# Fifteen small loads, one weight load, a low-part computation and the sums of padding pieces change place on GpSimd's queue in a windowed attention kernel

## The chip, the core and the metric

The kernel runs as one launch on 1 core of a Trainium2 chip. The metric is the device time of the launch in microseconds. Before the change the median of 2 runs is 196.64 us (195.97 to 197.3).

## The reference, cut to what matters

Two layers follow one another on x of shape (4, 16, 16, 192): a windowed attention block with an MLP, and a block-diagonal mix in a Hartley transform. The change touches the attention and the preparation of the MLP's first weight.

```
h = layernorm(x); pad 16x16 to 28x28, cut into 14x14 windows (4 per image: one whole, three mostly padding)
q, k, v = h @ qkv_w + qkv_b                      # 12 heads of 16
bias = einsum(q, Rh)[..., :, None] + einsum(q, Rw)[..., None, :]
attn = softmax(q @ k.T * 0.25 + bias);  o = attn @ v
x1 = x + o @ proj_w + proj_b
out = x1 + gelu(layernorm(x1) @ fc1_w + fc1_b) @ fc2_w + fc2_b
y = out + dht(shrink(mix(dht(out)))) / size      # second layer
```

## The kernel before, in words

Each engine runs a list written out by hand, with semaphores between them, so a wait holds up everything behind it on its engine. The 192 channels are two halves f of 96; heads 0 to 5 come from half 0, heads 6 to 11 from half 1. An early stage (to about 31 us) makes q, k, v and the products with the relative positions for half 0. Then a loop over steps n = 0 to 14, each of six slots u, runs the heads as a pipeline:

- step n computes the score blocks S of head n on TensorE (L1407 for the four whole windows, L1411 for the two edges) and VectorE takes their row maxima (L1155). VectorE splits the maxima into two parts (L1173, L1175), TensorE turns them (`max_rows`, L1472), ScalarE copies them (L924), and SyncE sends them by two DMAs into rows of the head's q operand (L572, L573);
- three steps later TensorE computes the same scores, shifted by the maxima and transposed (E, L1435), ScalarE takes the exponential (L908, L914, L915), and TensorE multiplies by the values (`values_g` L1449, and once per two heads `values_w` L1464 for the edges). In `values_w` an edge's values are three accumulating products: own keys, and two pieces of pad keys, c = 0, 1, 2;
- in steps -1 to 1 the q, k and relative products of half 1 are made between the scores of heads 0 and 1. Each q or k is kept as a high part (ScalarE) and a low part (VectorE: `q_low` L1050, `k_low` L1065), and `turned` (L1057) makes a transposed copy of q for the second relative product. `rel_low` is L1043.

The operands of a head, `qop` and `kop`, are rings of six buffers (`NOP`, `NOK`; the sixth is `k_last`, `q_last`), filled by DMAs. GpSimd issues, for head h, two loads of k (L659), two of q (L682, heads 5 to 11; SyncE's L563 does it for heads 0 to 4) and one of the relative rows (L686). From head 6 on it first waits until the E products 2 and 3 of head h - 6 are full, since the buffer is free only then. GpSimd also issues all fifteen small `later_inputs` in one go behind head 4 (L693), the raw fc1 weight behind head 6 (L690), and after the loop scales fc1 (L714), adds the projection's bias to x (L718), and prepares the second layer's matrices (L721 to L731). VectorE makes fc1's low part at two slots, (12, 5) and (13, 1) (`fc1_low`, L1119).

## Time and profile before

| | us |
|---|---|
| median of 2 runs | 196.64 |
| the profiled execution's own time | 194.02 |
| its span in the trace | 191.9 |
| TensorE busy | 175.7 (92%) |
| VectorE busy | 116.0 (60%) |
| ScalarE busy | 86.1 (45%) |
| GpSimd busy | 70.0 (36%) |

A share of the whole span mixes the attention loop (31 to 104 us) with the MLP and the second layer (104 to 191 us). GpSimd's share, too, is an average: it is busy mostly before 105 us, and its issuing of DMAs counts as busy in these rows. In a row of the timeline, the text in brackets is how long the engine stood idle just before, and what ended that.

### The profile page before, as it was taken

What the parts mean: (1) busy time and instruction counts of PE and PEld (TensorE: products, weight loads), DVE (VectorE), ACT (ScalarE), POOL (GpSimd) and SP (SyncE); (2) the same over time, 40 slices, a digit from 0 to 9 for tenths busy, and PEclk for the clock granted to TensorE, in tenths of its full rate; (3) what the DMA queues carried; (4) which work ended last, traced back from release to release, by engine and by line L of the source; (5) the groups of instructions that cost most, each with busy time, mean ns of one, the idle gap of its engine ahead of it and who ended that gap; (6) DMA issues with size and microseconds to landing.
All of it is one profiled execution on the core that took longest, in us unless ns stands there. A gap on an engine that the chain in (4) does not pass through costs nothing.

```text
span 191.9 us, 4131 instructions
## 1 busy us (share of the span) xinstructions
PE 175.7 (92%) x1494; PEld 153.0 (80%) x1494; DVE 116.0 (60%) x307; ACT 86.1 (45%) x230; POOL 70.0 (36%) x126
## 2 busy tenths in 40 slices
PE   7999999995699778997998999999999989999892
PEld 7876996793588567886876997788999989789892
DVE  6828675999588657898745755720021365679632
ACT  3595545442287548786795103464200124072210
POOL 1732449999357555589508020730000000000000
PEclk9999999998599999999999999999999999999999
DMA  5891327998969997760234000000011260000015
GB/s 140 224 216 25 107 89 207 218 211 152 206 165 229 216 231 201 207 162 4 51 108 148 21 0 0 3 0 0 3 41 44 79 158 10 2 0 3 0 30 134
DMA packets 9741, 19.41 MB, mean 101 GB/s; under 512 B 2301, under 2 KB 6415, under 8 KB 9722
## 3 DMA queue, kind: packets, MB, share of 16 engines
q0 software_dynamic: 3936, 11.45, 24.6%
q1 hardware_dynamic: 5050, 7.24, 15.3%
q10 hardware_dynamic: 736, 0.46, 0.9%
q8 instruction: 12, 0.20, 0.4%
q14 instruction: 7, 0.06, 0.1%
HBM read 6.75 MB, written 1.57 MB: 43 GB/s over the span
## 4 chain that ended last, share of the span: by engine, by line
PE 48%; DVE 3%; ACT 1%; issue 1%; ACTq 0%
PE bank L1601 9%; PE bank L1618 8%; PE bank L1636 4%; PE bank L1551 3%; PE bank L1628 3%; PE bank L1435 2%; PE bank L1687 2%; PE bank L1674 2%; PE bank L1449 2%; PE bank L1698 2%; PE bank L1578 1%; PE bank L1657 1%; PE bank L1715 1%; PE bank L1714 1%; PE bank L1655 1%
## 5 line engine op out<-in xcount | busy, mean ns | idle before, releaser
L1155 DVE TENSOR_REDUCE negmax<-bank 98x2 f32<-98x392 f32 (+1 forms) x72 | 34.7, 526 | 7.4 <-PE bank L1407 7.2
L1435 PE MATMUL bank<-qop,kop 128*98 128x196 f32 (+4 forms) x140 | 22.8, 264 | 1.2 <-DMA qop<-maxt 0.9
L908 ACT ACTIVATE arena<-bank 98x392 f32<-98x392 f32 x48 | 21.0, 490 | 3.7 <-PE bank L1435 3.5
L1407 PE MATMUL bank<-kop,qop 126*98 126x196 f32 x80 | 16.9, 301 | 5.0 <-DMA qop<-arena 3.7
L1435 PEld LDWEIGHTS bank<-qop,kop 128*98 128x98 f32 (+4 forms) x140 | 18.7, 174 | 2.1 <-DMA qop<-maxt 1.4
L1601 PE MATMUL bank<-h2t,wf 96*128 96x512 f32 x72 | 17.4, 399 | 0.4 <-ACT h2t L937 0.4
L1407 PEld LDWEIGHTS bank<-kop,qop 126*98 126x98 f32 x80 | 11.4, 180 | 7.2 <-issue 2.6
L1601 PEld LDWEIGHTS bank<-h2t,wf 96*128 96x128 f32 x72 | 13.3, 188 | 3.9 <-issue 0.6
L1618 PE MATMUL bank<-wf,arena 128*128 128x192 f32 x96 | 15.8, 326 | 0.0
L1618 PEld LDWEIGHTS bank<-wf,arena 128*128 128x128 f32 x96 | 15.7, 190 | 0.1
L1240 DVE TENSOR_TENSOR arena<-bank,arena 128x384 f32<-128x384 f32 x4 | 2.2, 557 | 22.2 <-PE bank L1618 22.2
L1367 PE MATMUL bank<-arena,wqkv 96*96 96x392 f32 (+1 forms) x48 | 15.2, 456 | 0.0
L659 POOL DMA_DIRECT2D kop<-arena x20 | 10.5, 534 | 12.0 <-ACT arena L908 6.0
L947 ACT ACTIVATE arena<-bank,f1s 128x512 f32<-128x512 f32 x12 | 8.2, 687 | 9.3 <-PE bank L1601 9.3
L612 POOL TENSOR_TENSOR rstd<-veps,mhalf 128x2 f32<-128x2 f32 (+1 forms) x6 | 5.2, 874 | 19.6 <-DVE veps L1005 19.6
L1367 PEld LDWEIGHTS bank<-arena,wqkv 96*96 96x96 f32 x48 | 7.4, 163 | 5.0 <-issue 4.2
L914 ACT ACTIVATE arena<-bank 112x128 f32<-112x128 f32 (+1 forms) x24 | 6.6, 275 | 8.8 <-PE bank L1435 8.8
L1449 PE MATMUL bank<-arena 98*32 98x196 f32 x192 | 10.4, 333 | 0.0
L1342 PE MATMUL bank<-arena 96*84 96x64 f32 x128 | 10.4, 238 | 0.0
L1342 PEld LDWEIGHTS bank<-arena 96*84 96x84 f32 x128 | 10.2, 155 | 0.1
L953 ACT COPY arena<-bank 96x256 f32<-96x256 f32 x4 | 1.5, 368 | 18.0 <-PE bank L1628 18.0
L847 ACT CAST arena<-bank 84x64 fp32r<-84x64 f32 (+5 forms) x20 | 6.6, 425 | 5.5 <-PE bank L1342 5.5
(179 smaller groups left out, 386.5 us busy)
## 6 DMA issues: line engine op xcount, KB each, us to landing
kop<-arena POOLq DMA_DIRECT2D x20, 173.0 KB, 5.0
qop<-arena POOLq DMA_DIRECT2D x10, 227.5 KB, 5.9
qop<-arena SPq DMA_DIRECT2D x10, 130.0 KB, 5.0
qop<-arena POOLq DMA_DIRECT2D x10, 130.0 KB, 5.0
arena<-in_relw SPq DMA_DIRECT2D x2, 441.0 KB, 5.2
xt<-in_x_tok SPq DMA_DIRECT2D x4, 192.0 KB, 3.4
scratch<-arena SPq DMA_DIRECT2D x4, 192.0 KB, 2.0
k_last<-arena POOLq DMA_DIRECT2D x4, 173.0 KB, 3.6
```

Of the source, the lines that this page charges most:

```text
L659: pool.dma_start(raw(ko(h)[32 * copy:32 * copy + 32]), raw(k2[j:j + HH * (HD - 1) + 1:HH, f])).then_inc(k_loaded[h % NOK], 16)
L908: nc.scalar.activation(pg[:, e], src[0:HWIN, 0:2 * WIN], ACT.Exp, scale=HD ** -0.5).then_inc(emptied(key), 1)
L947: nc.scalar.activation(gl[:, m, 512 * n:512 * n + 512], ps(key)[:, :], ACT.Gelu, bias=f1s[:, m:m + 1]).then_inc(emptied(key), 1)
L1155: nc.vector.tensor_reduce(negmax[0:rows, n % 2, at:at + cols], ps(key)[0:rows, 0:cols * width].rearrange("p (t k) -> p t k", t=cols), AX.X ...
L1342: ins = mm(ps(key)[0:84, 64 * i:64 * i + 64], relw[:, axis, r % WS], rhs, start=True, stop=True)
L1367: ins = mm(ps(key)[0:CF, 0:c1 - c0], wqkv[:, c, C * x + CF * f:C * x + CF * f + CF], h1t[:, c, c0:c1], start=c == 0, stop=c == 1)
L1407: ins = mm(ps(key)[0:HWIN, WIN * t:WIN * t + WIN], qo(h)[0:126, c0:c0 + HWIN], ko(h)[0:126, WIN * u:WIN * u + WIN], start=True, stop=True)
L1435: ins = mm(ps(key)[0:rows, at:at + n], ko(h)[:, c0:c0 + rows], rhs, start=True, stop=True)
L1449: ins = mm(ps(key)[32 * b:32 * b + 32, 0:WIN], vaug[0:HWIN, 2 * b + c, h], pg[:, b, WIN * c:WIN * c + WIN], start=c == 0, stop=c == 1)
L1601: ins = mm(ps(key)[:, :], wf1[:, w, c, 128 * m:128 * m + 128], h2t[:, x, c, 512 * n:512 * n + 512], start=i == 0, stop=i == 5)
L1618: ins = mm(ps(key)[:, C * t:C * t + C], gl[:, m, 128 * (2 * n + t):128 * (2 * n + t) + 128], wf2[:, m], start=m == 0, stop=m == 5)
L1636: ins = mm(ps(key)[:, at:at + CF], src[:, s, 128 * j:128 * j + 128], cas[:, s], start=True, stop=True)
```

## The change

- `later_inputs` (fifteen small loads) are no longer issued together behind head 4 but three behind each of heads 5 to 9.
- The raw fc1 weight's two loads move from behind head 6 to behind the whole loop of loads.
- The low part of q of half 1 (`q_low(1, g)`) goes from VectorE to GpSimd (`q_low_by_pool`, four instructions, reading the exact copy in memory). The transposed copy `turned(1)` goes from VectorE to ScalarE.
- The two pieces of an edge's pads are added by GpSimd in place (`sum_pads`, two additions for a head, 84 or 96 rows by 128), and `values_w` has two products for an edge instead of three (8 matmuls instead of 12 in a call). `sum_pads(m)` stands on GpSimd's queue ahead of head m + 6's loads for m = 0 to 5, ahead of the fc1 loads for 6 and 7, ahead of each fc1 scaling for 8 and 9, and among the bias additions for 10 and 11.
- The turning of the last head's maxima moves from slot (12, 1) to (12, 4).

On GpSimd's queue, at the loads of heads 6 to 8, the order before was (L659 loads k, L682 q, L686 the relative rows, L690 the raw fc1 weight):

```order
L659 DMA kop<-arena 32x1x1384 x2
L682 DMA qop<-arena 32x1x1040 x2
L686 DMA qop<-arena 56x1x1040
L690 DMA wf_raw<-in_fc_w 96x768 x2
L659 DMA kop<-arena 32x1x1384 x2
```

On the same queue at the same heads the order now is (L688, L713, L717 are the k, q and relative loads, L721 the small inputs, L670 the pads' sums):

```order
L670 TENSOR_TENSOR arena<-arena 84x128
L670 TENSOR_TENSOR arena<-arena 96x128
L688 DMA kop<-arena 32x1x1384 x2
L713 DMA qop<-arena 32x1x1040 x2
L717 DMA qop<-arena 56x1x1040
L721 DMA ln<-in_ln_g 96x2x1
L721 DMA ln<-in_ln_b 96x2x1
L721 DMA half<-in_half 96x4
L670 TENSOR_TENSOR arena<-arena 84x128
L670 TENSOR_TENSOR arena<-arena 96x128
L688 DMA kop<-arena 32x1x1384 x2
```

Between one head's loads and the next there now stand three small loads and two additions. The two big loads of fc1 are gone from there.

Still on GpSimd, behind the last head's loads, the order before was (L710 loads fc1 a second time, L714 scales it, L718 adds the projection's bias):

```order
L686 DMA q_last<-arena 56x1x1040
L710 DMA arena<-in_fc_w 96x768 x2
L714 TENSOR_TENSOR wf<-wf_raw,ln 96x768 x2
L718 TENSOR_TENSOR xt<-xt,pb 128x192 x8
L721 TENSOR_TENSOR arena<-w 96x48
```

At the same place the order now is (L747 loads the raw fc1 weight, L749 the second copy, L758 scales, L768 adds the bias):

```order
L747 DMA wf_raw<-in_fc_w 96x768 x2
L749 DMA arena<-in_fc_w 96x768 x2
L670 TENSOR_TENSOR arena<-arena 84x128
L670 TENSOR_TENSOR arena<-arena 96x128
L758 TENSOR_TENSOR wf<-wf_raw,ln 96x768
L670 TENSOR_TENSOR arena<-arena 84x128
L670 TENSOR_TENSOR arena<-arena 96x128
L758 TENSOR_TENSOR wf<-wf_raw,ln 96x768
L670 TENSOR_TENSOR arena<-arena 84x128
L670 TENSOR_TENSOR arena<-arena 96x128
L768 TENSOR_TENSOR xt<-xt,pb 128x192 x4
```

The raw weight's loads now stand directly ahead of the additions and the scaling that need them, and the sums of heads 8 to 10 stand behind the wait for that weight.

The diff, cut to its core:

```diff
 # SyncE
                 if h == 1:
                     sp.wait_ge(*is_full(("rel", 1, 1, 1)))
+                    sp.wait_ge(q_lowered, 4)
                     sp.dma_start(raw(k_last[64:128, :]), raw(kop[64:128, 0])).then_inc(krows_set[OWN], 16)
 # GpSimd
+            def q_low_by_pool(g):
+                pool.wait_ge(*is_read(("q", 1, g)))
+                c0, c1 = GROUPS[g]
+                for piece, b0, nb in ((("G", 0, 2),), (("G", 2, 2),), (("B", 0, B), ("R", 0, B)))[g]:
+                    exact = qf[:, 1] if g == 2 else qf[:, 1, 512 * g:512 * g + 512]
+                    nc.gpsimd.tensor_tensor(win(q2[:, 1, 1], piece, b0, nb), nat(exact, piece, nb),
+                                            win(q2[:, 1, 0], piece, b0, nb).bitcast(F32),
+                                            ALU.subtract).then_inc(q_lowered, 1)
+                    lowered[0] += 1
+                    pool.wait_ge(q_lowered, lowered[0])
+            def sum_pads(m):
+                for e, t, rows in ((4, edges(m)[0], 84), (5, edges(m)[1], 96)):
+                    pool.wait_ge(*is_read(("E", m, e)))
+                    if e == 5:
+                        pool.wait_ge(pads_summed, 2 * m + 1)
+                    nc.gpsimd.tensor_tensor(t[0:rows, 128:256], t[0:rows, 128:256], t[0:rows, 256:384],
+                                            ALU.add).then_inc(pads_summed, 1)
             def load_k(h):
+                if h >= NOK:
+                    if h > NOK:
+                        pool.wait_ge(pads_summed, 2 * (h - NOK))
+                    sum_pads(h - NOK)
...
-                    if h == HH:
-                        for c in range(2):
-                            pool.dma_start(wf1_raw[:, c], a["fc1_w"][CF * c:CF * c + CF, :]).then_inc(wf1_in, 16)
+                    if OWN <= h < 2 * OWN:
+                        for dst, src in later_inputs[3 * (h - OWN):3 * (h - OWN) + 3]:
+                            pool.dma_start(dst, src, allow_slow_non_contiguous=True).then_inc(late_in, 16)
+                    if h + 1 < OWN:
+                        load_k(h + 1)
                     if h == OWN - 1:
-                        for dst, src in later_inputs:
-                            pool.dma_start(dst, src, allow_slow_non_contiguous=True).then_inc(late_in, 16)
-                    if h + 1 < NH:
+                        pool.wait_ge(krows_set[4], 1)
+                        for g in range(3):
+                            q_low_by_pool(g)
+                    if OWN <= h + 1 < NH:
                         load_k(h + 1)
...
+            for m in range(NH - NOK, 8):
+                pool.wait_ge(pads_summed, 2 * m)
+                sum_pads(m)
...
             pool.wait_ge(late_in, 15 * 16)
             for c in range(2):
+                pool.dma_start(wf1_raw[:, c], a["fc1_w"][CF * c:CF * c + CF, :]).then_inc(wf1_in, 16)
...
             pool.wait_ge(wf1_in, 32)
             for c in range(2):
+                if c:
+                    pool.wait_ge(wf1_high, c)
+                pool.wait_ge(pads_summed, 2 * (8 + c))
+                sum_pads(8 + c)
+                pool.wait_ge(pads_summed, 2 * (9 + c))
                 nc.gpsimd.tensor_tensor(wf1[:, 0, c], wf1_raw[:, c], ln2[:, c, 0:1].to_broadcast([CF, MLP]),
                                         ALU.mult).then_inc(wf1_high, 1)
+            pool.wait_ge(wf1_high, 2)
             for t in range(NT):
+                if t in (0, 4):
+                    if t:
+                        pool.wait_ge(xpb_done, t)
+                    sum_pads(10 + t // 4)
+                    pool.wait_ge(pads_summed, 2 * (11 + t // 4))
                 nc.gpsimd.tensor_tensor(xt[:, t], xt[:, t], pb[:], ALU.add).then_inc(xpb_done, 1)
 # ScalarE
+                    if (n, u) == Q_STEPS[-1]:
+                        for g in range(3):
+                            act.wait_ge(*is_read(("q", 1, g)))
+                        nc.scalar.copy(qw.rearrange("p (w b h) -> p b h w", w=W, b=B),
+                                       qf[:, 1].rearrange("p (b h w) -> p b h w", b=B, h=H)).then_inc(q_turned, 1)
-                    if u == 2 and 1 <= n <= NH:
+                    if u == (4 if n == NH else 2) and 1 <= n <= NH:
 # VectorE
-                if (n, u) in Q_STEPS:
-                    q_low(1, Q_STEPS.index((n, u)))
-                if (n, u) == Q_STEPS[-1]:
-                    turned(1)
...
-            for g in range(2):
-                q_low(1, g)
 # TensorE
-                pe.wait_ge(*is_read(("E", 2 * i + 1, 4)))
-                pe.wait_ge(*is_read(("E", 2 * i + 1, 5)))
-                for c in range(3):
+                pe.wait_ge(pads_summed, 4 * (i + 1))
+                for c in range(2):
...
-                    if u == 1 and 1 <= n <= NH:
+                    if u == (4 if n == NH else 1) and 1 <= n <= NH:
                         max_rows(n - 1)
```

## Rows read from the trace of the kernel before

**Rows 1.** The page's first line: span and instructions.
```profile
span 191.9 us, 4131 instructions
```

**Rows 2.** Stretches: length, busy us (count) per engine, TensorE clock, DMA share, GB/s.
```profile
40.00:50.00 10.00, 5.69 (x49) 4.71 (x48) 8.64 (x24) 2.87 (x10) 9.52 (x18) 0.82 0.87 176
60.00:70.00 10.00, 7.52 (x98) 6.07 (x92) 6.55 (x17) 6.07 (x20) 5.95 (x13) 1.00 1.00 232
...
48.00:50.00 2.00, 0.22 (x2) 0.03 (x1) 1.10 (x4) 0.00 (x0) 1.56 (x4) 0.50 0.89 197
52.00:54.00 2.00, 2.00 (x15) 1.91 (x13) 1.45 (x5) 1.67 (x6) 0.00 (x0) 0.70 0.89 168
```

**Rows 3.** Timeline of TensorE: start, length, line, shapes, count, [idle before, what ended it].
```profile
42.06 1.35 PE L1342 MATMUL bank<-arena 96*84 96x64 f32 x16
45.26 0.27 PE L1472 MATMUL bank<-first,negmax 128*32 128x128 f32 x1 [1.46 <-DVE negmax L1175]
49.98 0.65 PE L1407 MATMUL bank<-kop,qop 126*98 126x196 f32 x2 [1.78 <-DMA qop<-arena]
...
68.50 0.40 PE L1407 MATMUL bank<-kop,qop 126*98 126x196 f32 x2 [1.42 <-DMA qop<-arena]
...
84.41 0.39 PE L1407 MATMUL bank<-k_last,q_last 126*98 126x196 f32 x2
87.82 0.28 PE L1472 MATMUL bank<-first,negmax 128*32 128x128 f32 x1 [0.88 <-DVE arena L1135]
93.73 0.86 PE L1464 MATMUL bank<-arena 112*32 112x128 f32 x24
```

**Rows 4.** Timeline of VectorE, early steps and step 11.
```profile
32.74 0.62 DVE L1050 SCALAR_TENSOR_TENSOR arena<-bank,first,arena 96x392 fp32r<-96x392 f32 x1 [0.69 <-ACT arena L865]
...
35.09 1.05 DVE L1057 COPY arena<-arena 96x1024 f32<-96x1024 f32 x1
...
42.99 1.12 DVE L1043 TENSOR_TENSOR arena<-bank,arena 84x448 fp32r<-84x448 f32 x2 [0.32 <-ACT arena L847]
...
85.10 1.43 DVE L1173 CAST negmax<-negmax 128x16 fp32r<-128x16 f32 x1
```

**Rows 5.** Timeline of SyncE's queue: head 3's q loads.
```profile
42.19 1.29 SPq L563 DMA_DIRECT2D qop<-arena  x2
```

**Rows 6.** Timeline of GpSimd, loads of heads and the work behind them.
```profile
36.80 0.58 POOL L693 DMA_DIRECT2D pb<-in_proj_b  x1
...
43.61 2.55 POOL L693 DMA_DIRECT2D w<-in_w  x4
46.12 1.03 POOL L659 DMA_DIRECT2D k_last<-arena  x2
...
54.67 0.99 POOL L659 DMA_DIRECT2D kop<-arena  x2 [5.10 <-PE bank L1435]
...
56.96 0.55 POOL L686 DMA_DIRECT2D qop<-arena  x1 [0.17 <-issue]
...
79.63 0.56 POOL L686 DMA_DIRECT2D q_last<-arena  x1 [0.16 <-issue]
82.47 1.04 POOL L710 DMA_DIRECT2D arena<-in_fc_w  x2 [2.28 <-DMA q_last<-arena]
83.52 2.91 POOL L714 TENSOR_TENSOR wf<-wf_raw,ln 96x768 fp32r<-96x768 f32 x2
86.38 4.46 POOL L718 TENSOR_TENSOR xt<-xt,pb 128x192 f32<-128x192 f32 x8
90.81 0.28 POOL L721 TENSOR_TENSOR arena<-w 96x48 f32<-96x48 f32 x1
```

**Rows 7.** DMA issues: KB each, median us to landing; whole run, then 70 to 80 us.
```profile
wf_raw<-in_fc_w POOLq DMA_DIRECT2D x2, 288.0 KB, 5.8
...
kop<-arena POOLq DMA_DIRECT2D x2, 173.0 KB, 3.3
...
q_last<-arena POOLq DMA_DIRECT2D x1, 227.5 KB, 4.3
```

22 lines of the change are left out of this document (17 added, 5 removed).

## The prediction, made before the change was run

> **What bounds the kernel now.** I read the views in this order: the span [rows 1], the busy time by stretches [rows 2], TensorE's timeline with its idle gaps [rows 3], then VectorE's, SyncE's and GpSimd's queue around each gap [rows 4 to 6], and last how long loads take to land [rows 7]. Behind about 104 us nothing changes but the time at which it starts, so only the attention loop counts. There TensorE mostly runs its list without a gap. Its gaps are of two kinds. Some are waits for a head's loads: 1.78 us before head 3 (49.98), 1.42 us before head 7 (68.50). Some are waits for VectorE's maxima: 1.46 us at 45.26, 0.88 us at 87.82 [rows 3]. In 40 to 50 us TensorE is busy 5.69 of 10 us, and its clock falls to 0.50 of full, the lower of its two levels (1.2 GHz), in 48 to 50 us, and is back only within 52 to 54 us [rows 2]. The DMA engines are full at 60 to 70 us (share 1.00, 232 GB/s) and busy at 0.87 with just 176 GB/s at 40 to 50 us, when the small loads are under way [rows 2].
>
> **The change part by part.**
>
> *VectorE's relief.* Off VectorE go three low parts, the third one narrower, 0.62 us each at most, and one copy of 1.05 us [rows 4]: at most 2.9 us. I value it at nothing. TensorE's wait at 45.26 hangs on a chain that the relief does not touch: VectorE itself stood idle 0.32 us at 42.99 waiting for ScalarE's part of the relative product [rows 4], and the maxima come behind that. What is late next is the same relative product. The bounds are 0 and a gain of 0.3 us. The copy on ScalarE costs about the same 1.05 us at a time when ScalarE is mostly idle (2.87 busy of 10 us in 40 to 50) [rows 2]; cover gone, it would delay k's high parts by 1 us.
>
> *Low parts on GpSimd.* An addition of 192 columns takes 4.46/8 = 0.56 us, one of 48 columns 0.28 us, and one of 768 columns 2.91/2 = 1.46 us [rows 6]. Between these, in proportion, the four instructions of 392, 392, 112 and 128 columns take 0.87, 0.87, 0.40 and 0.43 us, with the waits between them some 2.8 us, from 36.8 to 39.6 us, where the small loads stood [rows 6]. Head 5's load of k must wait for the relative product that ends at 42.06 + 1.35 = 43.4 us anyhow [rows 3]. It then goes out near 44.0 instead of 46.12 [rows 6]. Cost nothing.
>
> *Small loads gone from 36.8 to 46.2 us.* Fifteen issues filled this, (46.16 - 36.80)/15 = 0.62 us each [rows 6]. Head 3's q loads are issued at 42.19 and TensorE gets them at 49.98 [rows 5, 3]: some 7 us for loads that land in 3.3 to 4.3 us when the engines are less full [rows 7]. At 4.3 us they would be there at 43.5 + 4.3 = 47.8 us, before TensorE asks at 48.2 us. The wait of 1.78 us goes. With TensorE busy earlier the clock should rise earlier as well; the stretch at half clock after the wait is about 3.2 us, so this gains 0 to 1.6 us. I take 0.4, near the low end, because head 4's q loads hang on the maxima of head 1 and come hardly sooner. Together step 3 ends 2.2 us sooner (bounds 0 and 3.7).
>
> *GpSimd's queue in heads 6 to 11.* This is the term that decides. Before, it waited for buffers: 5.10 us idle ahead of 54.67 [rows 6]. Now from head 6's k load on the queue has, for a head, the five loads, 56.96 + 0.55 - 54.67 = 2.84 us [rows 6], a pair of pad sums, and behind heads 6 to 9 three small loads, 3 x 0.62 = 1.86 us. A pad sum of 128 columns lies between the rows of 48 and 192 columns: 0.43 us, a pair with its wait 0.95 us (bounds 0.56 and 1.12 us), and 0.1 us for the next wait. That is 5.75 us a head, against a step of TensorE of (84.41 - 68.50)/4 = 4.0 us [rows 3]. The queue that waited for buffers now never stands still: head 11's last load starts 5 x 3.89 + 4 x 1.86 + 2.29 = 29.2 us behind head 6's first. With the first at 54.67 - 2.2 = 52.5 us this is 81.7 us, against 79.63 before [rows 6]. Landing takes 4.3 us in the nearest row (bounds 3.3, a k load, and 5.8, the fc1 loads) [rows 7]. Step 11 then starts at 86.0 us instead of 84.41 [rows 3]: **+1.6 us**. In the steps 7 to 10 TensorE waits about 2 us for each head; in steps 6 and 7 it is still some us ahead of before, since the two fc1 loads, 576 KB, no longer lie in the full stretch, and loses that lead by step 11. All matmuls saved in `values_w` before step 11 fall into these waits and bring nothing.
>
> *From step 11 on.* The 0.88 us at 87.82 came from VectorE's cast of 1.43 us at 85.10 [rows 4], long for 16 columns; it ran beside GpSimd's scaling of fc1, which began at 83.52 and lasted to 86.4 us [rows 6], and the scaling is now later: **-0.9 us**. The rule for such a cast in the Trainium skill's "SBUF — State Buffer", section "Who interferes with whom", is that VectorE's copy or cast and a GpSimd instruction hold one port pair exclusively, whoever starts first. By that rule the 24 new additions could hold a cast up in every step. The sum would be by it at most 2 x 0.43 us a step in the maxima. In the row above 1.43 us of blockage cost TensorE 0.88 us, so 0.9 us of blockage should cost about 0.3 us, and only where TensorE isn't waiting for loads. That is no more than a third of the price of one new wait for loads. Without the rule, too, I take 0 for the additions, since only that one cast of the rows is long. Three calls of `values_w` (heads 6 to 11) lose a third of 0.86 us each [rows 3]: **-0.9 us**. Turning the last maxima later costs nothing, since they are needed two steps on.
>
> *fc1.* Its raw loads are issued at about 86.0 us, when head 11's last load has landed (the wait for that was 2.28 us at 82.47 [rows 6]), last issue at 87.0, and land by 4.3 us later: 91.3. Then pads 8 (0.95), scaling (1.46), pads 9 (0.95) end at 94.7 us. `values_w` of heads 8 and 9 needs pads 9 in step 13, at 93.73 [rows 3], which is 93.73 + 1.6 - 0.9 - 0.3 = 94.1 now. That is a wait of **+0.5 us** (bounds 0 and 2). The bias additions (4.46 us [rows 6]) and the second layer's matrices then end near 105 us, ahead of where they are read.
>
> **Sum**: +1.6 - 0.9 - 0.9 + 0.5 = +0.3 us on the profiled execution's 194.02 us (191.9 of span, 2.1 around it). The median of the runs shown is 196.64, 2.6 us above it; on that scale the forecast is **196.9 us**, no change. A measurement of this kernel tells about 2% (3.9 us) from no change.
>
> **Rivals.**
>
> *A. GpSimd's queue doesn't bind* (faster). For it: it is idle for 5.10 and other gaps in 50 to 80 us, and DMA was full at 60 to 70 us. Against it: 5.75 us of work a head by rows. If it did not bind, the waits for loads (1.78 and 1.42), the half clock's 1.6, the 0.88 at 87.82 and six savings of 0.29 would all come off: 7.4 us from 196.64, 189.2. In part, with small loads at 0.45 us and pad sums at 0.28 us, head 11 comes 12 x 0.17 + 10 x 0.15 = 3.5 us sooner: 193.4. Chance 0.17, most of it between these two.
>
> *B. The queue's tail carries over to fc1* (slower). The place is the wait for the raw fc1 weight, behind which pads 8 and 9 and so `values_w` in step 13 now stand, and VectorE's `fc1_low` at (12, 5) and (13, 1). It decides once the weight lands later than I have it, us for us. If the early gain doesn't come (+2.2) and loads land in 5.8 us instead of 4.3 (+1.5 for head 11, +1.5 again for fc1, of which 1.0 is not yet in the sum), the time is 196.9 + 2.2 + 1.5 + 1.0 = 201.6. For it: the clock fell when TensorE stood still around 45 us, and now it stands still in four steps. Against it: with loads spread over 5.75 us, the engines are less full. Chance 0.17.
>
> *C. The new waits drop the clock in steps 7 to 10.* Then each step is slower but still waits for GpSimd's queue; only the last one shows, about +1.5 us: 198.4. It is inside the forecast's range.
>
> **How the numbers follow.** No change in this sense 0.66, A 0.17, B 0.17. The unknown costs on the forecast's own case: early gain -1.5 to +2.2, landing -1.0 to +1.5, pads -1.9 to +0.9, fc1 -0.5 to +1.5. They don't all fall on one side; together some 3.5 us each way hold eight in ten: 193.3 to 200.5.
>
> **What would show it.** Head 3's L1407 begins near 48 us without a DMA wait. GpSimd shows no idle gap from head 6's k load, near 52.5, to head 11's last load near 81.7 us. TensorE waits about 2 us for loads ahead of steps 8, 9 and 10; step 11 begins near 86 us; `values_w` counts x16. The cast in step 11 is short. Wrong would be idle gaps in GpSimd's queue there (A), or a wait of over 1 us of `values_w` or VectorE behind GpSimd after 92 us (B).

## The result: slower by 2.8%, and the profile after

| | before | after |
|---|---|---|
| median, us | 196.64 (193.92 to 198.51, 10 runs) | 200.45 (199.24 to 201.62, 11 runs) |
| the profiled execution's own time, us | 194.02 | 200.1 |
| its span, us | 191.9 | 198.3 |
| TensorE busy, us | 175.7 (92%) | 178.4 (90%) |
| VectorE busy, us | 116.0 (60%) | 114.6 (58%) |
| ScalarE busy, us | 86.1 (45%) | 88.1 (44%) |
| GpSimd busy, us | 70.0 (36%) | 84.8 (43%) |

The ratio of after to before is 1.0283, with a 95% interval of 1.0236 to 1.033. (It is larger than the quotient of the medians, 1.019, because runs over 1.5% above the fastest of their kernel are left out of it, and all of those are runs of the kernel before.) The forecast was 196.9 us, no change. The time lies just inside the upper end of its range (200.5), but no change was forecast, and the kernel got slower.

The first lines of the page after (a digit of the second is TensorE's clock in tenths, in 40 slices of the span, 9 being full):

```profile
span 198.3 us, 4100 instructions
...
PEclk9999999997596966999999999999999999999999
```

The loss has one place. I read TensorE's timeline at the same landmarks in both traces. Step 4 begins at 54.24 us (54.23 before) and step 5 at 57.77 (57.76 before); step 11 begins at 90.21 instead of 84.41 [rows 3], 5.8 us late. What follows takes as long as before: from the last landmark, the projection (at 104.56 us before and 110.97 now), to the end of the span it is 87.3 us in both.

TensorE's timeline after, with the kinds of row shown in [rows 3] (start, length, line, shapes, count, idle before and what ended it; L1517 is `values_w`, L1461 the scores, L1525 the turning of the maxima):

```profile
46.30 0.27 PE L1525 MATMUL bank<-first,negmax 128*32 128x128 f32 x1 [1.85 <-DVE negmax L1225]
...
49.18 0.62 PE L1461 MATMUL bank<-kop,qop 126*98 126x196 f32 x2
...
54.24 0.43 PE L1461 MATMUL bank<-kop,qop 126*98 126x196 f32 x2 [0.37 <-DMA qop<-arena]
...
60.50 0.74 PE L1517 MATMUL bank<-arena 112*32 112x128 f32 x16 [1.67 <-POOL arena L670]
...
72.92 1.08 PE L1517 MATMUL bank<-arena 112*32 112x128 f32 x16 [3.55 <-POOL arena L670]
...
83.53 0.65 PE L1517 MATMUL bank<-arena 112*32 112x128 f32 x16 [0.99 <-POOL arena L670]
...
90.21 0.39 PE L1461 MATMUL bank<-k_last,q_last 126*98 126x196 f32 x2 [0.22 <-DMA q_last<-arena]
...
99.86 0.65 PE L1517 MATMUL bank<-arena 112*32 112x128 f32 x16 [1.47 <-POOL arena L670]
```

Four calls of `values_w` wait for GpSimd's L670, the sum of pads: 1.67 + 3.55 + 0.99 = 6.2 us between step 5 and step 11, and 1.47 us later. Before, that product waited for nothing of GpSimd's. The waits for loads of 1.42 us before head 7 and 0.54 us before head 8 are gone in exchange, and so is one of 0.94 us at 63.34 for the maxima's DMA. These waits do not add up to the 5.8 us by themselves: 6.2, and 0.22 for `q_last`, less 2.9 of old waits and 0.6 of matmuls saved, make 2.9. The other 2.9 us are TensorE's own work, which took longer: from `values_w` of step 7 to step 8 it is 5.09 us (72.92 to 78.01) against 3.19 before (69.50 to 73.23, less the wait of 0.54). The view of waits sums it up (waiting engine, its line, what it waited for: us in total, times, longest):

```profile
PE bank L1517 <- POOL arena L670: 7.7, 4, 3.5
...
POOL arena L670 <- DMA wf_raw<-in_fc_w: 3.7, 1, 3.7
```

GpSimd's timeline after says why the sums came late (L670 sums pads; L688, L713, L717 load k, q and the relative rows of a head; L721 are the small loads):

```profile
36.95 3.03 POOL L657 TENSOR_TENSOR arena<-arena 96x392 fp32r<-96x392 f32 x4
44.64 1.02 POOL L688 DMA_DIRECT2D k_last<-arena  x2 [4.67 <-PE bank L1396]
...
54.50 1.03 POOL L688 DMA_DIRECT2D kop<-arena  x2 [2.32 <-ACT arena L964]
55.73 0.98 POOL L713 DMA_DIRECT2D qop<-arena  x2 [0.20 <-ACT arena L971]
56.88 0.56 POOL L717 DMA_DIRECT2D qop<-arena  x1 [0.17 <-issue]
57.43 0.67 POOL L721 DMA_DIRECT2D ln<-in_ln_g  x1
58.08 0.66 POOL L721 DMA_DIRECT2D ln<-in_ln_b  x1
58.74 0.54 POOL L721 DMA_DIRECT2D half<-in_half  x1
59.30 1.06 POOL L670 TENSOR_TENSOR arena<-arena 84x128 f32<-84x128 f32 x2
60.67 1.02 POOL L688 DMA_DIRECT2D kop<-arena  x2 [0.32 <-issue]
...
71.71 1.06 POOL L670 TENSOR_TENSOR arena<-arena 84x128 f32<-84x128 f32 x2
...
86.31 0.56 POOL L717 DMA_DIRECT2D q_last<-arena  x1 [0.17 <-issue]
...
95.46 1.05 POOL L670 TENSOR_TENSOR arena<-arena 84x128 f32<-84x128 f32 x2 [3.73 <-DMA wf_raw<-in_fc_w]
```

TensorE wants the sums of heads 0 and 1 in step 5, at 60.50 - 1.67 = 58.83 us. Their second pair stands behind head 6's five loads and three small ones and ends at 59.30 + 1.06 = 60.36. From head 6's first load (54.50) to head 11's last (86.31) the queue does 31.8 us of work without a gap longer than 0.32 us. A head from 6 to 9 takes 6.2 us of it (the k loads start at 54.50, 60.67, 66.81, 73.09 and 79.36), while TensorE wants a step in about 4. So each pair comes later than the one before, 1.67 us in step 5 and 3.55 in step 7, until the small loads end behind head 9.

The clock fell twice in these steps. Stretches of the kernel after (length, busy us and count of TensorE, its weight loads, VectorE, ScalarE and GpSimd, then the granted clock, DMA share, GB/s):

```profile
60.00:70.00 10.00, 8.87 (x98) 7.46 (x98) 6.98 (x17) 6.15 (x20) 8.49 (x17) 0.83 0.57 159
70.00:80.00 10.00, 7.08 (x76) 5.85 (x77) 4.29 (x10) 3.45 (x11) 8.68 (x17) 0.66 0.49 130
...
62.00:64.00 2.00, 2.00 (x17) 1.52 (x10) 0.71 (x3) 0.74 (x3) 1.83 (x4) 0.50 0.67 207
70.00:72.00 2.00, 0.00 (x0) 0.00 (x0) 0.00 (x0) 0.00 (x0) 1.98 (x4) 0.79 0.72 166
74.00:76.00 2.00, 2.00 (x21) 1.23 (x14) 0.77 (x3) 0.32 (x1) 1.62 (x4) 0.50 0.71 229
```

In 70 to 72 us three engines do nothing while GpSimd issues small loads. Behind each of the first two waits TensorE runs for some time at 0.50, the lower of its two levels (1.2 GHz). The DMA engines are at a share of 0.57 and 0.49 there, where [rows 2] had 1.00: transfers don't bind.

### The profile page after: what moved, and what is told of

The parts are those of the page before. It is cut to its first block, busy times and chain, and to the rows that moved or that the text cites. A ratio compares the mean times of both kernels' runs of the same rounds, so it can differ in the third digit from the quotient of the medians.

```text
span 198.3 us, 4100 instructions
## 1 busy us (share of the span) xinstructions
PE 178.4 (90%) x1446; PEld 155.6 (78%) x1446; DVE 114.6 (58%) x303; ACT 88.1 (44%) x231; POOL 84.8 (43%) x155
## 4 chain that ended last, share of the span: by engine, by line
PE 63%; DMA 9%; POOL 8%; DVE 7%; issue 5%; ACT 4%; SPq 1%; POOLq 0%; ACTq 0%; DVEq 0%
PE bank L1654 9%; PE bank L1671 8%; PE bank L1421 5%; PE bank L1689 4%; PE bank L1407 3%; PE bank L1396 3%; PE bank L1503 3%; PE bank L1604 3%; PE bank L1681 3%; DMA qop<-arena 3%; DMA wf_raw<-in_fc_w 3%; DMA xt<-in_x_tok 2%; POOL arena L670 2%; PE bank L1489 2%; PE bank L1740 2%
## 5 line engine op out<-in xcount | busy, mean ns | idle before, releaser
L1205 DVE TENSOR_REDUCE negmax<-bank 98x2 f32<-98x392 f32 (+1 forms) x72 | 35.2, 527 | 8.4 <-PE bank L1461 7.5
L1489 PE MATMUL bank<-qop,kop 128*98 128x196 f32 (+4 forms) x140 | 24.0, 274 | 0.1
L964 ACT ACTIVATE arena<-bank 98x392 f32<-98x392 f32 x48 | 21.6, 491 | 3.9 <-PE bank L1489 3.0
L1489 PEld LDWEIGHTS bank<-qop,kop 128*98 128x98 f32 (+4 forms) x140 | 20.5, 189 | 0.9 <-issue 0.9
L1461 PE MATMUL bank<-kop,qop 126*98 126x196 f32 x80 | 17.1, 305 | 1.5 <-DVE negmax L1205 1.2
L670 POOL TENSOR_TENSOR arena<-arena 84x128 f32<-84x128 f32 (+1 forms) x24 | 12.1, 503 | 7.0 <-DMA wf_raw<-in_fc_w 3.7
L1461 PEld LDWEIGHTS bank<-kop,qop 126*98 126x98 f32 x80 | 11.8, 187 | 3.5 <-DVE negmax L1205 1.5
L1503 PE MATMUL bank<-arena 98*32 98x196 f32 x192 | 11.9, 367 | 0.3 <-ACT arena L964 0.3
L688 POOL DMA_DIRECT2D kop<-arena x20 | 10.2, 517 | 4.3 <-ACT arena L964 2.3
L1517 PE MATMUL bank<-arena 112*32 112x128 f32 (+1 forms) x96 | 4.4, 305 | 7.7 <-POOL arena L670 7.7
L955 ACT COPY arena<-bank 128x196 f32<-128x196 f32 x12 | 3.9, 323 | 15.7 <-PE bank L1503 15.5
```

The costliest lines, as they stand in the source:

```text
L670: nc.gpsimd.tensor_tensor(t[0:rows, 128:256], t[0:rows, 128:256], t[0:rows, 256:384], ALU.add).then_inc(pads_summed, 1)
L688: pool.dma_start(raw(ko(h)[32 * copy:32 * copy + 32]), raw(k2[j:j + HH * (HD - 1) + 1:HH, f])).then_inc(k_loaded[h % NOK], 16)
L964: nc.scalar.activation(pg[:, e], src[0:HWIN, 0:2 * WIN], ACT.Exp, scale=HD ** -0.5).then_inc(emptied(key), 1)
L1205: nc.vector.tensor_reduce(negmax[0:rows, n % 2, at:at + cols], ps(key)[0:rows, 0:cols * width].rearrange("p (t k) -> p t k", t=cols), AX.X ...
L1461: ins = mm(ps(key)[0:HWIN, WIN * t:WIN * t + WIN], qo(h)[0:126, c0:c0 + HWIN], ko(h)[0:126, WIN * u:WIN * u + WIN], start=True, stop=True)
L1489: ins = mm(ps(key)[0:rows, at:at + n], ko(h)[:, c0:c0 + rows], rhs, start=True, stop=True)
```

## The experiments

Two explanations stood at the start, and a third came later. The first: GpSimd's queue is too long for a step (**its time**), and `values_w` feels it by the pads' sums. The second: the small loads slow the heads' loads down because they lie among them on the DMA engines (**the transfers**). The third: the waits matter by the fall of **the clock** that they cause. Each kernel below starts from the kernel after unless its diff says otherwise; each computes the whole result. Ratios are to the kernel before, on the same chip.

### The small loads back in one block

```diff
-                    if OWN <= h < 2 * OWN:
-                        for dst, src in later_inputs[3 * (h - OWN):3 * (h - OWN) + 3]:
-                            pool.dma_start(...)
                     if h == OWN - 1:
                         ...                      # low parts of q
+                        for dst, src in later_inputs:
+                            pool.dma_start(...)
```

> The changed kernel with its fifteen small loads back in one go behind head 4 (behind the four low parts of q), all else as changed. Theory Q (GpSimd's queue: values_w stands still because sum_pads of the odd head lies behind a head's loads and three small loads): the four waits of values_w before step 12 (1.67, 3.55 and 0.99 us) are gone, TensorE's clock stays full from step 5 on, and only the wait for the raw fc1 weight (about 1.5 us) is left; 194 to 196.5 us where the kernel before takes 196.6. Rival P (the pad sums are too much for the queue by themselves): values_w still waits over 1 us in two or more steps, 199 us or more. Rival D (it is the small transfers, not their issue, that hold things up): the wait ahead of head 3 comes back (1.8 us) and steps 5 to 10 are as slow as in the changed kernel, about 201.

Measured: 192.57 us, ratio 0.9765 (0.9665 to 0.9865). With only fifteen issues moved back, the loss became a gain, a larger one than I had expected at best (194 us). The sums of pads are not too much for the queue by themselves. Its waits of `values_w` for GpSimd are 0.26 us and

```profile
90.17 0.65 PE L1516 MATMUL bank<-arena 112*32 112x128 f32 x16 [0.46 <-POOL arena L670]
```

and its GpSimd issues k loads at 53.76, 58.00, 62.32, 66.59, 70.85 and 75.12, one each 4.27 us. That is what a head's loads and a pair of sums cost on this queue, and it is a little more than a step of TensorE, 3.96 us on average from step 5 (57.77) to step 11 (81.53) here. There is no slack in it, and three small loads of 0.5 to 0.7 us make 6.2 of it.

### Three pieces again: no sums of pads

```diff
 # GpSimd: all calls of sum_pads are left out
-                pe.wait_ge(pads_summed, 4 * (i + 1))
-                for c in range(2):
+                pe.wait_ge(*is_read(("E", 2 * i + 1, 4)))
+                pe.wait_ge(*is_read(("E", 2 * i + 1, 5)))
+                for c in range(3):
```

> The changed kernel without sum_pads: values_w multiplies three pieces again and waits for ScalarE alone; the small loads stay three behind each of heads 5 to 9. Theory Q: nothing on TensorE waits for GpSimd's arithmetic; GpSimd has 4.7 us a head against a step of 4.0, so the loads of heads 8 to 10 come late by 1 to 3 us in all; 196 to 198.5 us. Rival P: the pads were all of the loss; 195 or less. Rival D: as slow as the changed kernel, 200 us, since the small loads are still there.

Measured: 193.43 us, 0.9815 (0.9715 to 0.9914). The small loads are in the loop as in the kernel after, and TensorE's longest waits in the loop are for loads, 1.16 us at 65.97 and 2.32 us at 72.49, and 1.03 us at 90.21 for the maxima's DMA. So the small loads in the loop don't cost the loss either, taken alone. The time missed what I had expected (196 to 198.5) and lies where the rival had it that puts the whole loss down to the sums (195 or less); e1, which keeps the sums and is as fast, speaks against that rival. GpSimd takes 4.7 us a head here (k loads from 54.12 to 72.90, four heads), more than the 4.0 us of a step, and still nothing is lost: a queue that is longer than the step needs time to use up its lead.

### Neither

```diff
 # e1's edit and e2's edit together
```

> The changed kernel without sum_pads (three pieces, as in e2_three_pieces) and with the small loads behind head 4 (as in e1_small_back): the fourth corner of the square of small loads in or out of the loop and pads summed or not. What is left of the change is the relief and the raw fc1 weight behind the loop. Theory Q (the two share one queue, so their costs are not additive: each alone fits, both do not): 192.5 to 194.5, while the changed kernel (both) is at 200. Additive costs would put it at 193.4 - (200.45 - 192.6) = 185.6 us.

Measured: 193.88 us, 0.9885 (0.9792 to 0.9977). That closes a square:

| | three pieces | pads summed |
|---|---|---|
| small loads in one block | 0.9885 | 0.9765 |
| small loads in the loop | 0.9815 | 1.0283 |

Either edit by itself takes nothing from the kernel (the intervals of these three overlap). Both together cost 4 to 5%. Costs that add up would not do this; a queue that has room for one of them but not for both does.

### The sums ahead of the small loads

```diff
 # behind head h's loads, h = 5 to 10
+                    if h >= OWN:
+                        if h > OWN:
+                            pool.wait_ge(pads_summed, 2 * (h - OWN))
+                        if h + 1 < NH:
+                            sum_pads(h - OWN)
                     if OWN <= h < 2 * OWN:
                         ...                      # three small loads
```

> The changed kernel with one move on GpSimd's queue: the pad sums of head h - 5 stand ahead of the three small loads behind head h instead of behind them (same instructions, same number). Theory Q in its form 'order': values_w in steps 5, 7 and 9 gets its sums about 2 us sooner, so the waits of 1.67 and 0.99 us go and the one of 3.55 us shrinks to under 2; the queue is as full as it was, so head 11's loads still end near 86 us; 197 to 199.5 us. Q in its form 'amount': what is won at values_w comes back as waits for loads, 200 us.

Measured: 199.01 us, 1.0117 (1.0039 to 1.0195). The amount of work on the queue is the same, the sums stand 1.9 us earlier in it. TensorE's longest waits are now

```profile
66.77 0.39 PE L1462 MATMUL bank<-kop,qop 126*98 126x196 f32 x2 [2.12 <-DMA qop<-arena]
69.82 1.08 PE L1518 MATMUL bank<-arena 112*32 112x128 f32 x16 [1.85 <-POOL arena L670]
...
81.48 1.08 PE L1518 MATMUL bank<-arena 112*32 112x128 f32 x16 [2.27 <-POOL arena L670]
```

The order is worth 1.0283 - 1.0117 = 0.017, some 3 us. The other 3.5 points up to 0.9765 are the amount. The work that is moved away from the sums comes to stand in front of the next head's loads, which may be what shows in the new wait of 2.12 us for q. It is not shown that all of it comes from the order: e5, further down, waits 1.93 us for the same load without any small load on GpSimd's queue.

### The relief of VectorE alone

The kernel before, with `q_low_by_pool` on GpSimd, `turned(1)` on ScalarE, and the two waits that they need, nothing else.

```diff
 # in the kernel before
+                        for g in range(3):
+                            q_low_by_pool(g)
 # ScalarE
+                        nc.scalar.copy(qw..., qf[:, 1]...).then_inc(q_turned, 1)
 # VectorE
-                if (n, u) in Q_STEPS:
-                    q_low(1, Q_STEPS.index((n, u)))
-                if (n, u) == Q_STEPS[-1]:
-                    turned(1)
```

> The kernel before with only the relief: the low part of q of half 1 on GpSimd and its turned copy on ScalarE; small loads, raw fc1 weight and the three pieces as before. My prediction's step 'relief is worth nothing': 196 to 197.3 us. Rival: VectorE was the bound in steps 0 to 2 and it brings 1 us or more; or the low parts, 2.8 us ahead of 9.3 us of small loads on GpSimd, delay head 5's loads and it costs 1 us or more.

Measured: 196.36 us, 1.0023 (0.9967 to 1.008). Nothing, as the prediction had it. One row surprised me: head 3's scores begin at 48.41 us with no wait, where the kernel before waits until 49.98, although all fifteen small loads are still issued ahead of head 5's (from 40.01 us; before from 36.80). In this trace, then, that wait did not need the small loads gone, only 3 us later.

### The small loads on SyncE's queue

```diff
 # SyncE, behind the maxima of heads 3 to 7; gone from GpSimd
+                if 3 <= h < 8:
+                    for dst, src in later_inputs[3 * (h - 3):3 * (h - 3) + 3]:
+                        sp.dma_start(...)
```

> The changed kernel with its fifteen small loads issued by SyncE, three behind the maxima's two DMAs of each of heads 3 to 7, and none by GpSimd. The transfers stay in the loop, their issue leaves GpSimd's queue. Theory Q: as good as with the small loads behind head 4 or better, since the wait ahead of head 5 (1.45 us there) goes as well: 190 to 192.5 us. Rival D (the small transfers themselves hurt in the loop): 197 or more. A third way: SyncE's issues (0.6 to 0.7 us each, 1.9 us a head) delay the maxima, which have a step's slack: 193 to 195.

Measured: 193.43 us, 0.9876 (0.9809 to 0.9942). The same bytes are issued inside the loop, from 57.9 to 78 us (48 to 78 us in the kernel after), and the loss is gone. What they cost in the kernel after was their place on GpSimd's queue. I had expected 190 to 192.5 us; the time is that of the third outcome, but its reason, late maxima, shows with only 0.60 us at 90.16, while TensorE waits for the heads' loads 1.93 us at 66.37, 0.65 us at 75.90 and 0.45 us at 80.33. A rule of the Trainium skill bears on it ("DMA: Bandwidth & Descriptors", section "Issuing engines are not separate DMA queues"): issuing on several engines saves only the time that the sequencer takes to initiate a DMA, and that is usually small relative to the DMA. The first half agrees, since nothing but issue time was moved here. The second half holds for each load taken alone, 0.54 to 0.88 us of issue against 2.6 to 4.8 us from issue to landing in the kernel after. Yet it was not small against the step: fifteen such issues on one queue made the difference of 4%.

### The time without the transfers

```diff
 # the small loads in one block, as in e1; in their place in the loop, behind heads 5 to 9:
+                        for i in range(3):
+                            pool.wait_ge(idled, 3 * (h - OWN) + i + 1)
+                            nc.gpsimd.tensor_tensor(idle[:], idle[:], idle[:], ALU.mult).then_inc(idled, 1)
```

`idle` is a tile of 128x232 that nobody else reads or writes.

> e1_small_back (small loads behind head 4) with three idle multiplications of 128 x 232 on GpSimd in the small loads' places behind each of heads 5 to 9: queue time of about 0.65 us each without any transfer. Theory Q: the loss comes back whole, values_w waits in steps 5, 7 and 9 as in the changed kernel, 199 to 202 us. Rival D: no transfers, no loss, 192.5 to 194.

Measured: 202.05 us, 1.0283 (1.0188 to 1.0377), the same ratio as the kernel after. GpSimd's and TensorE's timeline of this kernel:

```profile
59.50 1.89 POOL L725 TENSOR_TENSOR idle<-idle 128x232 f32<-128x232 f32 x3
```
```profile
62.53 1.08 PE L1523 MATMUL bank<-arena 112*32 112x128 f32 x16 [3.25 <-POOL arena L673]
...
74.75 1.06 PE L1523 MATMUL bank<-arena 112*32 112x128 f32 x16 [2.42 <-POOL arena L673]
...
85.42 0.65 PE L1523 MATMUL bank<-arena 112*32 112x128 f32 x16 [1.69 <-POOL arena L673]
```

1.89 us of idle work a head, with no transfer, brings back the waits at the same three calls and the whole loss. The explanation by the transfers is out.

### SyncE's queue, and the raw fc1 loads ahead of the pads of heads 6 and 7

```diff
 # e5's edit, and
             ...                                  # all heads' loads
+            for c in range(2):
+                pool.dma_start(wf1_raw[:, c], ...).then_inc(wf1_in, 16)
             for m in range(NH - NOK, 8):
                 ...
-            for c in range(2):
-                pool.dma_start(wf1_raw[:, c], ...).then_inc(wf1_in, 16)
```

> e5_small_on_sync with the raw fc1 weight's two loads issued right behind head 11's loads, ahead of the pad sums of heads 6 and 7 and of the wait for all landings, so that the weight is there when GpSimd comes to scale it. GpSimd's wait for it (3 us in e1_small_back) and TensorE's last wait in values_w (0.5 us) and VectorE's for the scaled weight (0.9 us) go: 0.5 to 1.5 us less than e5_small_on_sync, 189 to 191.5 us. Rival: GpSimd's tail has slack in e5 already, the same time as e5.

Measured: four runs, 191.95, 195.89, 195.97 and 196.25 us. Three lie together 2% above the fourth, so no ratio can be given. Expected were 189 to 191.5 us, and whether the edit helps on top of e5 stays open.

### The small loads where the queue has a gap

```diff
 # behind the low parts of q, where the queue waited 4.67 us for head 5's k
+                        for dst, src in later_inputs[:7]: ...
 # behind head 5's loads, ahead of the first sums
-                    if OWN <= h < 2 * OWN:
-                        for dst, src in later_inputs[3 * (h - OWN):3 * (h - OWN) + 3]: ...
+                    if h == OWN:
+                        for dst, src in later_inputs[7:]: ...
```

> The changed kernel with its fifteen small loads on GpSimd where its queue stands still in the changed kernel's trace: seven behind the low parts of q (4.67 us idle at 40 to 44.6) and eight behind head 5's loads (2.3 + 0.9 us idle around 50 to 54.5), none in the loop from head 6 on. Theory Q: values_w waits nowhere before step 12, head 5's loads are 4 us sooner than in e1_small_back so that its wait of 1.45 us ahead of step 5 goes; 190.5 to 192.5 us, at least as fast as e1_small_back (192.6). Rival: what is won there comes back as a wait for loads in steps 6 to 10, 193 to 194, since the six heads' loads come out no sooner.

Measured: 191.73 us, 0.9781 (0.9731 to 0.9831). In the kernel after GpSimd stood idle 4.67 us at 44.64 and 2.32 us at 54.50. Seven and eight issues fill just these gaps, and the k loads of heads 5 and 6 go out no later (44.09 and 53.85 us here, 44.64 and 54.50 there). It is no faster than e1 within the two intervals.

### e1 with the raw fc1 weight back behind head 6

```diff
 # e1's edit, and
+                    if h == HH:
+                        for c in range(2):
+                            pool.dma_start(wf1_raw[:, c], ...).then_inc(wf1_in, 16)
```

> e1_small_back (small loads behind head 4) with the raw fc1 weight's two loads back behind head 6, where the kernel before has them. My prediction's step 'the fc1 loads no longer lie in the full stretch and that is worth some us in steps 6 and 7': 1 to 3 us slower than e1, 194 to 195.5, with waits for loads near 62 to 70 us. Rival: the move is worth nothing or costs (GpSimd then waits 3 us for the weight at the end), 191 to 193.

Measured: 195.17 us, 0.9988 (0.9944 to 1.0031). That is 2.2% above e1's 0.9765, with these two issues, 576 KB, as the only edit between them. e4 and e6 point the same way: e4 has the raw weight in the loop, at 1.0023, and e6, which has it behind the loop, is at 0.9885, though their intervals just touch, and the last maxima are turned later in e6. So moving the raw weight out of the loop looks like the good part of the change, which the small loads on top of the sums hide. How the two loads cost their time is not shown. TensorE waits 2.98 us for `q_last` before step 5 (58.91), against 1.45 us in e1, but the raw weight's loads are issued only from 57.16 us on, when that wait had begun, and e6 waits 3.47 us at the same place without them. Of the waits for loads behind step 5 only one is over 0.2 us, 1.02 us before head 7 (70.11).

### TensorE kept busy through its waits

```diff
 # TensorE, ahead of the wait of values_w, i = 0 to 5
+                for _ in range((15, 32, 9, 0, 13, 0)[i]):
+                    mm(ps(key)[:, 0:128], zeros[:], zeros[:], start=True, stop=True)
```

Each matmul multiplies zeros, into a bank that is overwritten by the product behind it.

> The changed kernel with dummy matmuls of 128 x 128 zeros ahead of the waits of values_w (15, 32, 9, 0, 13 and 0 of them, about the length of its waits at 0.11 us each), written to the bank that values_w then overwrites. They keep TensorE busy, so that its clock does not fall in steps 5 to 9. Theory Q alone (GpSimd's queue paces these steps, the clock's fall is a by-product hidden behind it): the clock is full from 54 us on and the time moves by under 1 us, 199.5 to 201. Rival K (the fall to half clock is a real part of the loss): 2 us or more faster, 198.4 or less.

Measured: 205.95 us, 1.0503 (1.0448 to 1.0559). Inconclusive: a multiplication of zeros took twice what I had counted, and the dummies outran the waits.

```profile
60.86 3.56 PE L1511 MATMUL bank<-zeros 128*128 128x128 f32 x30
```

Fifteen took 3.56 us, 0.24 us each (each leaves two records), where the wait was 1.67 us.

### The same with half as many

```diff
-                for _ in range((15, 32, 9, 0, 13, 0)[i]):
+                for _ in range((7, 15, 4, 0, 6, 0)[i]):
```

> As e11_kept_busy with half the dummy matmuls (7, 15, 4, 0, 6 and 0): a dummy took 0.23 us there (7.36 us for 32) and not 0.11, so its dummies ran past the waits and delayed the steps themselves. Now they should fill the waits of 1.67, 3.55, 0.99 and 1.47 us and no more. Theory Q alone: the clock stays full and the time is within 1 us of the changed kernel, 199.5 to 201.5. Rival K (the fall of the clock is a real part of the loss): 198.4 or less.

Measured: 200.08 us, 1.0301 (1.0218 to 1.0383). Stretches and TensorE's timeline of this kernel:

```profile
60.00:70.00 10.00, 10.00 (x125) 8.81 (x123) 7.35 (x20) 6.75 (x24) 8.06 (x17) 1.00 0.57 153
70.00:80.00 10.00, 10.00 (x121) 8.82 (x120) 6.00 (x15) 5.11 (x18) 8.69 (x16) 1.00 0.53 137
```
```profile
62.61 0.65 PE L1519 MATMUL bank<-arena 112*32 112x128 f32 x16
...
73.45 0.65 PE L1519 MATMUL bank<-arena 112*32 112x128 f32 x16
...
83.59 0.65 PE L1519 MATMUL bank<-arena 112*32 112x128 f32 x16 [1.70 <-POOL arena L670]
...
90.39 0.40 PE L1461 MATMUL bank<-k_last,q_last 126*98 126x196 f32 x2 [0.33 <-DMA q_last<-arena]
```

The clock is full through 60 to 80 us, where the kernel after had 0.83 and 0.66. Still `values_w` of step 9 runs at 83.59 (83.53 there) and step 11 begins at 90.39 (90.21 there). TensorE got quicker between the waits and waited longer: 1.70 us in step 9 instead of 0.99. The dummies outran the waits here too. Step 5 itself began 2.2 us later than in the kernel after (59.99 us; step 4 had waited 1.55 us for its q), so its dummies found no wait to fill, and `values_w` began 2.5 us behind GpSimd's sums, which ended at 60.09. In step 7 it was 0.5 us. Even that did not move step 9. So neither the slow clock nor 2.5 us of extra TensorE work reaches the end; the queue sets it. The explanation by the clock is out for these steps.

### The fastest: gaps, and fc1 early

```diff
 # e9's edit, and the raw fc1 loads right behind head 11's loads, ahead of the pads of heads 6 and 7
```

> e9_small_in_gaps with the raw fc1 weight's two loads issued right behind head 11's loads, ahead of the pad sums of heads 6 and 7 and of the wait for all landings. Theory: GpSimd's wait for the weight (about 3 us) shrinks and with it the last wait of values_w (0.5 us) and VectorE's 0.9 us before step 14: 0.5 to 1.5 us less than e9. Rival: the two transfers, 576 KB, lie beside head 11's last loads and hold those up by as much: the same as e9 or slower.

Measured: 191.22 us, 0.9756 (0.9697 to 0.9814), faster than the kernel before by 2 to 3%, and than the kernel after by about 5%. GpSimd's and TensorE's timeline of this kernel:

```profile
50.40 2.56 POOL L721 DMA_DIRECT2D w<-in_w  x4
52.93 1.11 POOL L670 TENSOR_TENSOR arena<-arena 84x128 f32<-84x128 f32 x2
54.48 1.03 POOL L688 DMA_DIRECT2D kop<-arena  x2 [0.44 <-ACT arena L966]
...
60.32 1.02 POOL L688 DMA_DIRECT2D kop<-arena  x2 [1.82 <-ACT arena L966]
...
86.19 1.06 POOL L670 TENSOR_TENSOR arena<-arena 84x128 f32<-84x128 f32 x2 [0.82 <-DMA wf_raw<-in_fc_w]
```
```profile
60.63 0.65 PE L1519 MATMUL bank<-arena 112*32 112x128 f32 x16
...
76.20 0.40 PE L1463 MATMUL bank<-kop,qop 126*98 126x196 f32 x2 [1.01 <-DMA qop<-arena]
...
92.52 0.65 PE L1519 MATMUL bank<-arena 112*32 112x128 f32 x16
```

No call of `values_w` waits for a sum, the queue has 1.82 us in hand at 60.32, and its wait for the raw weight is 0.82 us instead of 3.73. Against e9 (0.9781) the difference is within what the two intervals allow, so the earlier fc1 loads by themselves are not shown to bring anything.

## Why the prediction was wrong, step by step

**The step that failed** is the one that it called the deciding term, "GpSimd's queue in heads 6 to 11". It had the queue's state right: it never stands still, and it runs late. It had wrong the way from there to TensorE, and it had the queue too short, as the next paragraph shows. I let the queue act only by the heads' loads ("step 11 then starts at 86.0 us", +1.6 us), and looked at the wait of `values_w` for pads only behind the loop, at fc1. But `pe.wait_ge(pads_summed, ...)` stands in all six calls, and `sum_pads(h - NOK)` stands on the queue behind the previous head's loads and its three small loads. So the queue's lateness reached TensorE in steps 5, 7 and 9, with 1.67, 3.55 and 0.99 us, before any load was late. The forecast waits of 2 us before steps 8, 9 and 10 are not in the trace. Step 11 began at 90.21: +5.8 us instead of +1.6. The text even named what was needed, that the queue does 5.75 us a head against TensorE's 4.0; what I didn't do is to ask of each thing on that queue who waits for it and when.

**The queue's sizes.** From head 6's first load to head 11's last I had 29.2 us and it took 31.8. A pair of sums took 1.06 us (0.95 taken, bounds up to 1.12), and small waits of 0.3 and 0.2 us stand before the k and the q issues, which the row of loads that I had read did not have. Head 6's load went out at 54.50, not at 52.5. With these sizes the prediction's own way, by the loads, also ends where the trace does: 2.0 us from the early gain that did not come, 2.6 us from the queue's length, less 0.4 us of landing (86.31 to 90.21, 3.9 us instead of 4.3), make the 4.2 us between 86.0 and 90.2, and TensorE's last 0.22 us before step 11 are a wait for `q_last`. The waits of `values_w`, with the clock behind them, bring TensorE there at 89.99. So both ways end within 0.22 us of each other in this kernel, and no run has the one without the other; what would be left of the loss if only the loads waited for this queue is not shown. In e3, with the sums earlier, head 11's loads have landed when TensorE asks for them, and step 11 still begins at 89.34 us.

**The early gain of 2.2 us** did not come. Head 3's wait for q did go, as said. But it began at 49.18, not at 48.2. Of this, 0.55 us is a shift between the two executions from their first 10 us on: TensorE's products with the weights of q and k begin at 10.11 us in this trace and at 9.54 in the one before, and step 1 at 38.54 and 37.99. It is not the change, as e1, e5 and e6, which share the early part with the kernel after, begin step 1 at 37.98, 37.95 and 37.93. Then the maxima kept TensorE waiting until 46.30 (1.85 us, 1.46 before), and the clock stayed at 0.50 until 54 us, longer than in [rows 2]. Step 4 then waited 0.37 us for its own q, which SyncE could only issue from 48.31 (47.27 before), and began at 54.24 against 54.23 before. That the two agree to the hundredth is chance, since the shift of 0.55 us is in it; counted from step 1, step 4 begins 0.54 us sooner than before, and a quarter of the forecast gain is there. The sentence that head 4's q loads "come hardly sooner" was the right one, and should have held for the whole term.

Why the maxima were later, the traces show in part. VectorE's timeline, then GpSimd's, of the kernel after (L1223 and L1225 split the maxima, L649 is the cast that makes the pads of k):

```profile
45.26 0.41 DVE L1223 CAST negmax<-negmax 128x16 fp32r<-128x16 f32 x1
45.70 0.45 DVE L1225 TENSOR_TENSOR negmax<-negmax 128x16 f32<-128x16 f32 x1
```
```profile
45.66 0.90 POOL L649 CAST arena<-arena 96x304 fp32r<-96x304 f32 x2
```

Head 5's earlier k load (44.64 instead of 46.12) drew that cast forward from 47.20. In the seven kernels in which it begins between 45.0 and 45.8 and no small loads stand ahead of it (after, e2, e3, e5, e8, e11, e13), the two instructions of VectorE together took 0.86 to 0.88 us and TensorE waited 1.84 or 1.85 us. In the five in which it begins at 50.0 us or later (e1, e4, e6, e7, e10), they took 0.34 or 0.35 us and TensorE waited 1.31 to 1.34. e9 and e12, with seven small loads ahead of it, lie at 0.59 and 0.92 us, with waits of 1.56 and 1.89. So the earlier load, which the prediction put at nothing, came with half a microsecond of wait here. No run moved the cast alone, and the first of the two instructions ends as the cast begins, so the cause is not shown.

**VectorE's relief, 0:** right, 1.0023 (0.9967 to 1.008) with it alone. The low parts on GpSimd took 3.03 us from 36.95 us (2.8 from 36.8 forecast), and were hidden; head 5's k load went out at 44.64 (44.0 forecast).

**The cast of 1.43 us, -0.9:** right. In step 11 it is

```profile
90.66 0.17 DVE L1223 CAST negmax<-negmax 128x16 fp32r<-128x16 f32 x1
```

and TensorE does not wait for the maxima there. (The 1.43 us were not all blockage, as the prediction had it: some 0.17 us are the cast itself.) What was taken for the 24 added additions, nothing, holds at TensorE, which waits for no maxima from step 5 on. On VectorE they can be seen. In the kernel before, this cast and the addition behind it took 0.17 or 0.18 us each in every step from 54 to 82 us. Now the cast took 0.52 us at 58.47 and 0.49 us at 65.45, and the addition 0.37 us at 78.72 and 0.43 us at 82.39; the last three ran beside a pair of sums (from 65.41, 77.99 and 82.32), the first beside the issue of a small load. By the exclusive port pair of the Trainium skill's "SBUF — State Buffer", section "Who interferes with whom", a cast could be held up by a whole addition, 0.45 us. The cast at 65.45 agrees, with 0.32 us above the usual, and the one at 58.47, with no sum beside it, is not of that kind.

**`values_w`, x16 instead of x24:** right in kind, 0.65 us against 0.86, 0.2 us a call and not 0.29.

**fc1, +0.5 (bounds 0 and 2):** 1.47 us. The raw loads went out at 89.67, the queue then waited 3.73 us for the weight, and the sums of heads 8 and 9 behind that wait came late.

**The rivals.** *A* (the queue doesn't bind) did not happen in this kernel, but it is what e1, e9 and e12 show, at its price: 191 to 193 us, where A said 189.2 to 193.4. *B* (the tail carries over to fc1) happened in its place, 1.47 us, and is the smaller part of the loss; the mark that was to show it, a wait of over 1 us of `values_w` behind GpSimd after 92 us, was there. The time B gave, 201.6, was close, in part by luck. Of its three items the missing early gain (2.2) and the late fc1 (1.0 more) came; the slow landing of head 11's loads (1.5) did not, and the longer queue (2.6) stood in its place. *C* had the clock falling in steps 7 to 10, hidden behind the queue. It fell, in steps 5 and 7, and e13 shows it hidden: full clock in those steps, and step 11 at the same time.

**In one sum:** 5.8 us at step 11; behind it 1.47 for the sums at fc1, 0.34 for fc1's low part (VectorE, at 103.29) and 0.25 for ScalarE at 107.44, less 0.88 of the wait that is gone and three calls of 0.2. That makes 6.4 us, and the span grew by 6.4. It compares two single executions; the ratio 1.0283 on 194.02 us is 5.5 us.

**Open** are the scatter of e8, whether fc1's earlier loads are worth anything in e12, how the raw weight in the loop costs its time in e10, what by itself lengthens VectorE's two instructions before 46.30, and how much of the loss would be left if only the loads waited for GpSimd's queue.

## What to carry to other kernels

Where an engine both issues loads and makes operands, add up its queue for a step, issues included, and hold it against the step of the engine that waits; if it is longer, follow **every** semaphore that the queue raises to its waiter, not the loads alone. Being longer than the step is not yet a loss: GpSimd took 4.27 us a head in e1 and 4.7 in e2 against some 4.0 and lost nothing, at 6.2 it did. Two edits that each fit into the slack may not fit together, so try them in a square rather than one by one. And put what is needed late into gaps that the trace shows on that queue, here 4.67 and 2.32 us, instead of spreading it evenly.

## What the runs showed of the hardware

- A small load costs the queue nearly what a big one does: 0.54 us for 1.5 KB (`half`), 0.67 us for 0.8 KB (`ln`), about 0.5 us for 173 KB of k. On SyncE's queue in e5 the same small issues took 0.42 to 0.48 us, with some longer.
- 1.89 us of arithmetic on GpSimd did the same harm as three DMA issues of together that length (1.0283 both, the wider interval 1.0188 to 1.0377): for what stands behind them they are alike.
- A granted clock of 0.83 and 0.66 of full over two stretches of 10 us cost TensorE nothing where it waited for another engine anyway: with 1.00 in both, the kernel was no faster (e13).
- VectorE's cast and addition on 128x16 took 0.17 or 0.18 us each in the loop of the kernel before. Beside GpSimd's additions of 84x128 and 96x128 in the kernel after, single ones took 0.37 to 0.49 us.
- A matmul of a 128x128 tile of zeros by another took 0.24 us at full clock and left two records (x30 for fifteen), twice the time that I had counted for it.
